# A four-layer graph network: the first projection with two buffers for each step, and filler matmuls on TensorE ahead of and inside stages between passes

**Profiler page.** The page is one execution under the profiler, slowest core; times in us unless marked ns, Lnnn a source line. Parts: engine busy times, 40 slices in busy tenths (PEclk is TensorE's granted clock), DMA queues, the critical chain, the costliest instruction groups (busy, mean ns, idle before and its releaser), DMA issues.

```text
span 10096.8 us, 208642 instructions
## 1 busy us (share of the span) xinstructions
PE 7802.1 (77%) x62828; PEld 6998.4 (69%) x62828; DVE 6909.7 (68%) x17234; ACT 3083.8 (31%) x3983; POOL 7185.7 (71%) x7644
## 2 busy tenths in 40 slices
PE   5877777767878888767777767688888878888887
PEld 4766677655667676656666666577777767777776
DVE  4777777765777777766665666777777767777777
ACT  2222222212111111131111111355555535555554
POOL 4777777753777777757777777577777767777776
PEclk6677777766999999978888898799999979999998
DMA  5333333321222222234444444211111111111111
GB/s 109 79 80 79 80 80 79 79 48 36 46 46 48 46 47 46 42 86 103 104 103 103 104 104 104 65 37 37 35 38 38 35 34 35 37 37 36 37 37 31
DMA packets 1227573, 619.18 MB, mean 61 GB/s; under 512 B 1067729, under 2 KB 1096355, under 8 KB 1226676
## 3 DMA queue, kind: packets, MB, share of 16 engines
q0 software_dynamic: 241248, 352.27, 16.1%
q1 hardware_dynamic: 985556, 257.15, 11.5%
HBM read 587.74 MB, written 24.85 MB: 61 GB/s over the span
## 4 chain that ended last, share of the span: by engine, by line
POOL 63%; issue 23%; PE 6%; DVE 4%; DMA 3%; ACT 1%; DVEq 0%; SPq 0%; ACTq 0%; POOLq 0%
POOL work L721 26%; POOL work L696 23%; POOL work L673 14%; PE psum L1063 1%; PE psum L1379 1%; DMA work<-kv_table,src_idx 1%; DVE big L1423 0%; PE psum L1019 0%; ACT big L797 0%; PE psum L1037 0%; PE psum L1084 0%; PE psum L996 0%; DVE big L1477 0%; PE psum L1402 0%; PE psum L1178 0%
## 5 line engine op out<-in xcount | busy, mean ns | idle before, releaser
L721 POOL DMA_INDIRECT work<-kv_table,src_idx x3224 | 3042.2, 944 | 1141.5 <-issue 1017.7
L1477 DVE TENSOR_TENSOR acc<-acc,psum 64x128 f32 (+1 forms) x4040 | 1134.1, 281 | 1064.2 <-PE psum L1063 840.9
L673 POOL DMA_INDIRECT work<-xt_table,src_idx x1487 | 1408.7, 947 | 495.3 <-issue 451.6
L1379 PE MATMUL psum<-big 128*128 128x192 bf16 x18918 | 1686.8, 251 | 0.8 <-issue 0.6
L1379 PEld LDWEIGHTS psum<-big 128*128 128x128 bf16 x18918 | 1597.5, 100 | 90.9 <-issue 80.4
L696 POOL DMA_INDIRECT work<-y_table,src_idx x1387 | 1319.9, 952 | 434.6 <-issue 420.5
L696 POOL DMA_INDIRECT work<-x_table,src_idx x1387 | 1314.3, 948 | 432.9 <-issue 419.6
L1063 PE MATMUL psum<-onehot,work 128*64 128x128 f32 x6464 | 915.8, 302 | 545.1 <-DMA work<-y_table,src_idx 191.6
L1459 DVE TENSOR_TENSOR onehot<-psum,dst_rel 128x1024 f32<-128x1024 f32 x1010 | 1223.4, 1211 | 122.1 <-issue 78.3
L1063 PEld LDWEIGHTS psum<-onehot,work 128*64 128x64 f32 x6464 | 807.3, 153 | 626.7 <-issue 420.9
L1477 DVE TENSOR_TENSOR big<-big,psum 64x128 f32 (+1 forms) x4040 | 1135.0, 281 | 28.5 <-DVE acc L1477 25.1
(11 more groups left out here) (255 smaller groups left out, 9760.0 us busy)
## 6 DMA issues: line engine op xcount, KB each, us to landing
work<-q_table SPq DMA_DIRECT2D x3232, 32.0 KB
work<-kv_table,src_idx POOLq DMA_INDIRECT x3224
edge_in<-in_edge_attr_dram SPq DMA_DIRECT2D x201, 256.0 KB
onehot_t<-code_line SPq DMA_DIRECT2D x50, 576.0 KB
edge_in<-in_edge_attr_dram SPq DMA_DIRECT2D x201, 128.0 KB
work<-xt_table,src_idx POOLq DMA_INDIRECT x1487
work<-x_table,src_idx POOLq DMA_INDIRECT x1387
work<-y_table,src_idx POOLq DMA_INDIRECT x1387
```

Of the source, the lines that this page charges most:

```text
L673: pool.indirect_dma_start(gin_rows[:, g % 4, k, :], None, xt_table, bass.IndirectOffsetOnAxis(src_idx[:, t:t + 1], 0)).then_inc(row_gather ...
L721: pool.indirect_dma_start(gathered_rows(u, width)[:, k, :], None, table, bass.IndirectOffsetOnAxis(src_idx[:, t:t + 1], 0)).then_inc(C["ga ...
L1379: mm = nc.tensor.matmul(dense_ps[:, q // 2, q % 2, :], slot(t, s)[:, q * P:(q + 1) * P], parts_of[:, t, :], start=False, stop=t == BLOCKS ...
L1477: nc.vector.tensor_tensor(to, to, of(k)[0:width, 0:P], ALU.add).then_inc(C["added"], 1)
```

**Old kernel.**

- median of 3 runs: 10096.51 us (10095.67 to 10098.33)
- profiled execution: 10098.67 us, its span 10096.8 us
- TensorE busy, mean granted clock: 7802.1 us (77%), 0.856
- GpSimd busy: 7185.7 us (71%)
- VectorE, ScalarE busy: 6909.7 us (68%), 3083.8 us (31%)
- GpSimd's share of the chain of waits: 63%
- first projection: start of one chunk's product to that of the next: 60.45, 65.11, 69.78 us: 4.66 us each
- first projection: copies of one chunk on ScalarE: 0.48 + 0.48 + 0.37 + 0.37 + 0.40 us
- stage after the first pass: granted clock, 2280 to 2440 us: 0.50
- the same, TensorE in the chain of one step: 1.94 + 1.90 + 1.83 us
- the same, idle TensorE ahead of it: 2245.78 to 2292.63 us
- stage between the passes of layer 3: granted clock, 8250 to 8300 us: 0.50

**Computes.**

```python
def reference(x, src, dst, edge_attr_32, edge_attr_64, ...):
    edge_index = jnp.stack([src, dst])
    # layer 0: q, k, v = x @ Wq, x @ Wk, x @ Wv; softmax over the edges of a node; sum of alpha * v[src]; @ Wo
    x = _layernorm(x + _L0_gnn_ref(x, ..., src, dst), axis=-1)
    # layer 1: x_t = mlp2(x), e_t = mlp2(edge_attr_32); sum of x_t[src] * e_t; its own layernorm
    x = _layernorm(x + _L1_gnn_ref(x, edge_attr_32, ..., edge_index), axis=-1)
    # layer 2: q, k, v, e = edge_attr_64 @ We.T; exp of the clipped score; weighted mean of v[src]
    x = _layernorm(x + _L2_gnn_ref(x, edge_attr_64, ..., edge_index), axis=-1)
    # layer 3: h = relu((sum of x[src] + x) @ W1 + b1); (sum of h[src] + h) @ W2 + b2
    x = _layernorm(x + _L3_gnn_ref(x, ..., edge_index), axis=-1)
    return x
```

**Change tried.** The first projection reads the nodes in place, has two of each buffer (transpose in PSUM, transpose in SBUF, product in PSUM, product in SBUF), runs the transpose of a chunk one chunk ahead, and counts the stores of even and odd chunks on two semaphores. The function `keep_busy` multiplies the identity with a constant tile into a bank that nobody reads; it is called ahead of the first projection (3 products of 128x512), ahead of the stage after the first pass (8 of 128x512, when the partial sums have been scattered), twice in each of its 15 steps (128x256), and ahead of the stage inside layer 3 (4 of 128x512).

```diff
+        chunk_p = [chunk_p, big[:, at + CP:at + CP + 3 * CD].rearrange("p (t f) -> p t f", f=3 * D)]
...
+        def table_of(K, i):
+            return K["table_odd" if i % 2 else "table"]
...
-            with sp.Fori(0, CHUNKS) as i:
+            for i in range(CHUNKS):
                 sp.wait_ge(K["proj"], parts * (i + 1))
...
+                sp.dma_start(kv_table.rearrange("(t p) f -> p t f", p=P)[:, tiles(i), :],
+                             chunk_p[i % 2][:, :, 0:2 * D]).then_inc(table_of(K, i), 16)
+                sp.dma_start(q_table.rearrange("(t p) f -> p t f", p=P)[:, tiles(i), :],
+                             chunk_p[i % 2][:, :, 2 * D:3 * D]).then_inc(table_of(K, i), 16)
...
-        def stage_nodes(act, K, i, first):
-            if not first:
-                act.wait_ge(K["xt_ps"], i)
-            nc.scalar.copy(stage_x, nodes[:, tiles(i), :]).then_inc(K["staged"], 1)
...
+        def put_projections(act, K, i, of):
+            act.wait_ge(K["proj_ps"], i + 1)
+            if i >= 2:
+                act.wait_ge(table_of(K, i), 32 * (i // 2))
+            for b in range(2):
+                nc.scalar.copy(chunk_p[i % 2][:, 2 * b:2 * b + 2, :], of[:, b, 0:6 * D].rearrange("p (t f) -> p t f", t=2)
+                               ).then_inc(K["proj"], 1)
+        def copy_projections(act, K):
+            def turn(i):
                 act.wait_ge(K["xt_ps"], i + 1)
+                if i >= 2:
+                    act.wait_ge(K["proj_ps"], i - 1)
+                copy_turned(chunk_t[i % 2], i % 2).then_inc(K["xt"], 1)
+            turn(0)
+            for i in range(CHUNKS):
                 if is_chunk(i + 1):
+                    turn(i + 1)
+                put_projections(act, K, i, bank[1 + i % 2])
...
+        def keep_busy(to, n):
+            for _ in range(n):
+                nc.tensor.matmul(to, ident[:], dst_rel[:, 0:to.shape[1]], start=True, stop=True)
...
         def project(pe, K, w):
-            def body(i, first):
-                if not first:
-                    pe.wait_ge(K["xt"], i)
-                turn_nodes(pe, i, K)
+            def turn(i):
+                if i >= 2:
+                    pe.wait_ge(K["xt"], i - 1)
+                turn_pairs(nodes[:, tile_range(i), :], i % 2).then_inc(K["xt_ps"], 1)
+            turn(0)
+            for i in range(CHUNKS):
+                if is_chunk(i + 1):
+                    turn(i + 1)
                 pe.wait_ge(K["xt"], i + 1)
-                if not first:
-                    pe.wait_ge(K["proj"], 2 * i)
-                project_chunk(K, w)
-            loop_chunks(pe, body)
+                if i >= 2:
+                    pe.wait_ge(K["proj"], 2 * (i - 1))
+                project_chunk(K, w, i % 2)
...
             turn_chunk_sums(pe, 0, O0, O0["whole"])
             turn_chunk_sums(pe, 1, O0, O0["whole"])
+            pe.wait_ge(parts_out, 16 * PART_TILES)
+            keep_busy(banks(3), 8)
             turn_mixed(0)
             project_mixed(0)
             for n in range(CHUNKS + 2):
                 if is_chunk(n + 2):
                     turn_chunk_sums(pe, n + 2, O0, O0["whole"])
+                keep_busy(banks(3)[:, 0:2 * P], 1)
                 if is_chunk(n - 1):
                     turn_normed(pe, K1, "mix", n - 1, 1)
                 if is_chunk(n + 1):
                     turn_mixed(n + 1)
+                keep_busy(banks(3)[:, 0:2 * P], 1)
                 if is_chunk(n - 2):
                     second(n - 2)
...
+            keep_busy(banks(3), 4)
             hidden(0)
             for i in range(CHUNKS):
...
+            pe.wait_ge(graph_out, 1)
+            keep_busy(banks(3), 3)
             pe.wait_ge(graph_out, 2)
             pe.wait_ge(weights_t, 1)
+            pe.wait_ge(nodes_in, NODES_IN)
             project(pe, K0, w_qkv)
```

More of the change, by code:

```diff
@@ L220, in build_gnn @@
         stored = sem("stored")
-        K0 = sems("kv0", "staged xt_ps xt proj_ps proj table")
+        K0 = sems("kv0", "xt_ps xt proj_ps proj table table_odd")
         O0 = sems("out0", "staged whole acc_ps den mixed mixed_ps mixed_t proj_ps added")
-        K1 = sems("mlp1", "staged xt_ps xt hid_ps hid leaky proj_ps proj table")
+        K1 = sems("mlp1", "xt_ps xt hid_ps hid leaky proj_ps proj table")
         O1 = sems("out1", "staged acc_ps added")
-        K2 = sems("kv2", "staged xt_ps xt proj_ps proj table")
+        K2 = sems("kv2", "xt_ps xt proj_ps proj table table_odd")
         O2 = sems("out2", "staged acc_ps den mixed")
-        M3 = sems("gin_mid", "staged xt_ps xt sum hid_ps hid proj_ps proj")
+        M3 = sems("gin_mid", "xt_ps xt sum hid_ps hid proj_ps proj")
         O3 = sems("out3", "staged acc_ps added")
@@ L301, in build_gnn @@
         chunk_p = big[:, at + 3 * CP:at + 3 * CP + 3 * CD].rearrange("p (t f) -> p t f", f=3 * D)
+        chunk_p = [chunk_p, big[:, at + CP:at + CP + 3 * CD].rearrange("p (t f) -> p t f", f=3 * D)]
+        assert 3 * CD <= 2 * CP
         chunk_m = big[:, at + 3 * CP + 3 * CD:at + 3 * CP + 4 * CD].rearrange("p (t f) -> p t f", f=D)
@@ L349, in build_gnn, with chunk_w @@
         chunk_v = [banks(n)[:, 0:CD].rearrange("p (t f) -> p t f", f=D) for n in (5, 2)]
-        def chunk_w(t):
-            return bank[1][:, t // 2, (t % 2) * 3 * D:(t % 2 + 1) * 3 * D]
+        def chunk_w(t, n=0):
+            return bank[1 + n][:, t // 2, (t % 2) * 3 * D:(t % 2 + 1) * 3 * D]
         def tiles(i):
@@ L449, in build_gnn, with wait_tables @@
         STORED = 16 * CHUNKS
+        def table_of(K, i):
+            return K["table_odd" if i % 2 else "table"]
+        def wait_tables(eng, K):
+            eng.wait_ge(K["table"], 32 * ((CHUNKS + 1) // 2))
+            eng.wait_ge(K["table_odd"], 32 * (CHUNKS // 2))
         def store_tables(sp, K, parts):
@@ L485, in load_windows @@
         def load_windows(sp, C, regs, edges):
[L487 to L490, removed]
+            wait_tables(sp, K0 if C is A0 else K2)
             def cuts(g, u):
@@ L756, in normalize @@
             last.then_inc(normed, 1)
-        def copy_projections(act, K, parts):
-            def body(i):
-                act.wait_ge(K["xt_ps"], i + 1)
-                if not is_first(i):
-                    act.wait_ge(K["proj_ps"], i)
-                copy_turned(chunk_t[0]).then_inc(K["xt"], 1)
-                if is_chunk(i + 1):
[L765 to L772, removed]
+        def put_projections(act, K, i, of):
[7 more added lines that the diff above has]
+            def turn(i):
+                act.wait_ge(K["xt_ps"], i + 1)
+                if i >= 2:
[3 more added lines that the diff above has]
+            for i in range(CHUNKS):
+                if is_chunk(i + 1):
+                    turn(i + 1)
+                put_projections(act, K, i, bank[1 + i % 2])
         def mix_act(act):
@@ L935, in turn_joined @@
                 copy_turned(chunk_t[0]).then_inc(K2["xt"], 1)
[L937 to L944, removed]
             for n in range(CHUNKS + 3):
@@ L951, in gated_out_act @@
                 if is_chunk(n - 3):
-                    projections(n - 3)
+                    put_projections(act, K2, n - 3, bank[1])
                 if is_chunk(n - 1):
@@ L1002, in turn_pairs @@
             return last
-        def turn_nodes(pe, i, K):
-            pe.wait_ge(K["staged"], i + 1)
-            turn_pairs(stage_x).then_inc(K["xt_ps"], 1)
+        def keep_busy(to, n):
+            for _ in range(n):
+                nc.tensor.matmul(to, ident[:], dst_rel[:, 0:to.shape[1]], start=True, stop=True)
         def turn_normed(pe, K, name, i, n=0):
@@ L1014, in turn_normed, with project_chunk @@
             turn_pairs(nodes[:, tile_range(i), :], n).then_inc(K["xt_ps"], 1)
-        def project_chunk(K, w):
+        def project_chunk(K, w, n=0):
             for t in range(CHUNK):
-                last = nc.tensor.matmul(chunk_w(t), chunk_t[0][:, t * P:(t + 1) * P], w[:], start=True, stop=True)
+                last = nc.tensor.matmul(chunk_w(t, n), chunk_t[n][:, t * P:(t + 1) * P], w[:], start=True, stop=True)
             last.then_inc(K["proj_ps"], 1)
         def project(pe, K, w):
-            def body(i, first):
-                if not first:
-                    pe.wait_ge(K["xt"], i)
-                turn_nodes(pe, i, K)
+            def turn(i):
[6 more added lines that the diff above has]
+                    turn(i + 1)
                 pe.wait_ge(K["xt"], i + 1)
-                if not first:
-                    pe.wait_ge(K["proj"], 2 * i)
-                project_chunk(K, w)
-            loop_chunks(pe, body)
+                if i >= 2:
+                    pe.wait_ge(K["proj"], 2 * (i - 1))
+                project_chunk(K, w, i % 2)
         def expand(C, u, to):
@@ L1796, in _ @@
             score_regs = [sp.alloc_register(f"sp_start{k}") for k in range(GROUP)]
-            sp.wait_ge(K0["table"], 32 * CHUNKS)
+            wait_tables(sp, K0)
```

(8 more changed lines are left out.)

**Estimate beforehand.** GpSimd's gathers, left alone by the change, were taken to hold most of the span; gains in three stages that nothing overlaps gave 10096.5 - 21 - 26 - 16 = about 10034 us, range 10003 to 10082 us.

**Effect.** The kernel now needs 0.64% less time.

The changed kernel takes 10032.22 us (median of four runs, 10030.15 to 10033.72) against 10096.09 us (median of four, 10095.22 to 10098.33): a ratio of 0.9936, 95% interval 0.9919 to 0.9953, 63.9 us less. Timed again later beside other kernels it took 10038.91 us against 10098.1 us, a ratio of 0.9942 (0.9925 to 0.9958). The profiled run has a span of 10028.3 us against 10096.8 us, 68.5 us less; the medians put the gain at 63.9 and 59.2 us. Of the page, GpSimd's busy time hardly changes (7185.7 us before, 7185.3 us after) and its share of the chain stays 63%; TensorE is busy for 7740.5 us instead of 7802.1 us although it does more work, and the mean granted clock goes from 0.856 to 0.867.

A forecast was written before the change was run, and what follows sets the result against it.

The forecast's parts named there:

- First projection, counted 21 us: First projection: two buffers cut a step from 4.66 to 3.61 us, gaining 17 us, or 30 with a faster clock; counted 21.
- The other way in: First projection: denser work lifts TensorE's clock, a step falls to about 2.1 us and the gain is 30 us.
- Stage after the first pass, counted 26 us: After the first pass: eight fillers lift the half clock, 2.7 us less in each of 15 steps, 40 us; counted 26.
- Stage inside layer 3, counted 16 us: Inside layer 3: four fillers lift the clock, 13 steps lose about 1.9 us each, 21 us at best; counted 16.
- The way to the other side: All three stages stay at half clock; fillers cost 26 and 7 us, the projection gains 17 us: about 10112 us.

**Why the prediction was right, and where it missed.**

The main cause of the outcome is shown: three short stages outside the long passes became 22.0, 23.7 and 23.4 us shorter in the profiles, the first by denser work of TensorE at an unchanged clock, the other two by a granted clock of 1.00 instead of 0.50 for most or all of their length. Without any filler product (a product whose result nobody reads) the kernel took 10078.4 us against 10097.5 us and both later stages had their old length to 0.1 us; with the old projection and the fillers of the two later stages alone it took 10062.2 us. The forecast of 10034 us was met by 10032.2 us. That it came within 2 us is partly luck: its terms missed by 1, 2 and 6 us in both directions, and the same kernel timed again took 10038.9 us.

**First projection, counted 21 us: 22.0 us.** The step was to be TensorE's own 3.61 us instead of 4.66 us; it is 3.47 us, since transposes and products overlap by 0.14 us. The products of nine chunks instead of eleven were to follow the stall behind the stores, and did. The stall was to stay, and ended 2.2 us earlier, at 56.58 us. With that, and with no transposes left between the last two chunks (5.49 us for both), the last product ends at 87.9 us, where 93 us, a gain of 17 us, was the forecast without a faster clock. The other way in, a clock lifted by denser work, did not come: TensorE is busy for 20.00 of 20 us at 0.50. (Its step of 2.1 us also counted a copy of 0.40 us that the change takes away.) So 21 us, a figure between a gain of 17 us and one of 30 us, came out right by luck, with one part too small and one that did not happen. The end of the stall is no part of the change: it lay between 56.3 and 58.2 us in six profiles with the new projection and at 57.3 and 58.8 us in two with the old one, and without any filler the gain was 20.2 us in the profile and 19 us in the medians. How much of it belongs to the buffers, to the transpose made a chunk ahead and to the copy that is gone, no run separates.

**Stage after the first pass, counted 26 us: 23.7 us.** The chain of a step was right: 5.67 us of TensorE halve, a step goes from 9.49 to 6.87 us, 2.62 us where 2.7 was said. Counting 15 such steps gave 40 us, which was too many, as the stage of 128.8 us holds 13.6 steps of 9.49 us; and the clock was full without a break only from about 2283 to 2348 us, some nine steps of 2.62 us, 24 us. The step that failed is who does the work. The prediction let the eight fillers lift the clock and doubted the small ones. With the eight alone the stage took 128.0 us, 0.8 us less than before; with the small ones alone it took 111.3 and 108.9 us in two profiles. In the changed kernel, too, the clock that the eight had lifted was at half again at 2273 us, before the first of the small ones had started (2274.3 us).

**Stage inside layer 3, counted 16 us: 22.2 us net.** The mechanism held and the size was taken too low, as a discount for a clock that might fall. It stayed at 1.00 through the stage: thirteen steps of 3.90 us became 2.08 us each, 23.7 us, and the fillers delayed the first product by 1.2 us (8.28 us from the start of the pass's last products to it, against 7.06 us), where 2 to 3 us were forecast. The forecast leaned on work that fills the array; whether it must fill it stays open. With four fillers of 64 rows the stage took 26.8 us, but the clock had risen 0.4 us before the first of them, during the pass's last products. In the changed kernel timed again it rose 0.3 us before the first filler as well, and in the first profile of it 2.2 us behind the first filler's start. Yet without a filler the same last products left it at 0.50, in the kernel before and in the one without fillers. So the gain needs the fillers, as what lifts the clock or as what keeps TensorE at work for the 3.4 us until the stage starts; which of the two, the runs do not separate.

**The way to the other side** (about 10112 us) needed a clock that stays at half in all stages with fillers. It rose in both later stages; even with one filler the stage inside layer 3 took 48.1 us, not more than its 50.3 us before.

TensorE's clock had two levels in every row of a steady stretch here, 0.50 and 1.00; values between stand in stretches in which it changed. The Trainium skill, "TensorE: Matmul & The Clock Gate", Part 1 (The HAM clock gate), states these two levels, 1.2 GHz when idle and 2.4 GHz when busy, and the traces agree on the levels. On what counts as busy the measurement decides: the busy time of a profile is not it. Inside layer 3 TensorE was busy for 10.00 of 10 us at 0.50 in each stretch from 8260 to 8300 us, and the same instructions held 1.00 once four fillers had run ahead of them.

The same section of the Trainium skill says that how many matmuls run at the low clock varies from run to run of one kernel. That agrees with 111.3 and 108.9 us in two kernels whose code is the same up to the end of that stage; in the two profiles of the changed kernel, 105.1 us both, the length shows none of it.

**What to carry to other kernels.**

Look at the granted clock of the short stages between long passes: they hide in a mean of 0.856, and here two of them, 179 us of 10097, ran at 0.50 throughout while the chain of waits went through TensorE. Read that chain first: the stage behind the second pass ran at 0.50 from 4310 to 4390 us as well, but VectorE was busy there for 18.4 of 20 us and the chain went through it, so a faster TensorE clock would have had little to give. Where such a stage has gaps for it, a small filler product inside each step can be worth more than a long warm-up ahead; where TensorE has no gaps but sits at half clock, a few long products that fill the wait ahead of it can be enough. Try each by itself, since which of the two matters could not be told from the profile before.

**What the runs showed of the hardware.**

- The busy time does not tell the clock's level. The same 13 products of 64x512 and 52 of 128x64 inside layer 3 (26 and 104 instructions) ran without a gap at 0.50 for 50 us or at 1.00 for 27 us, according to what TensorE did ahead of them.
- One 128x512 filler there was followed by 1.4 us of idle TensorE, and the full clock lasted from about 8210.5 to 8213.9 us. Four left no such gap, and it held to the end of the stage, with 128 rows or with 64.
- The moment of the rise was not the fillers' alone. Counted from the start of the pass's last products it came after 2.8 us (64-row fillers), 3.0 us (changed kernel again) and 5.8 us (changed kernel), the first two ahead of any filler; with no filler behind them, the same products of 3.65 us were followed by no rise at all, in two profiles.
- Work without a gap for 30 us in the first projection (20.00 of 20 us busy) did not lift the clock, while a stage that was busy for 16.54 of 20 us with two 128x256 fillers in each step rose to a mean of 0.84. Why the one and not the other is open; it wasn't tried.
